# Last learned layer of a graph network: VectorE adds four of sixteen units onto others before TensorE sums twelve, and the vector products are one matmul, 96 rows deep

### Which function is being tuned?

```python
xs = concat([x[src, :8], x[dst, :8]])                        # 16 scalars of each edge
xv = concat([x[src, 8:].reshape(E,8,3), x[dst, 8:].reshape(E,8,3)])   # 16 vectors
h = sqrt(2) * relu(emb @ W1 / sqrt(10))                      # 16 hidden units of each edge
w = (h @ W2 / 4).reshape(E, 7, 16, 8)                        # 7 weight matrices of each edge
s_out = PW_S * (xs . wa_s + (xv . y1) . wb_s / sqrt(3))
g_out = PW_S * (xs . wa_g + (xv . y1) . wb_g / sqrt(3))
v_out = PW_V * (xs y1 . wc / sqrt(3) + xv . wd / sqrt(3) + (xv y2 W3J) . we)
edge = concat([G * tanh(s_out), G * tanh(g_out) * v_out]) * norm
out = segment_sum(edge, dst)
```

### Which lines change?

VectorE adds the last four units of `prod` onto the first four, once for each group, in place. TensorE sums the twelve that are left, one unit of each of four tiles at a time (192 columns), where it summed two units (384 columns); ScalarE writes these sums straight to their place in the message layout, and VectorE's addition of two partial sums is dropped. The transposed hidden units get 32 rows more (the first 32 of them once again), so that one matmul 96 rows deep makes the vector products where two of 64 rows did; this takes one more, narrow transpose for each tile, another sum of weight terms in `w_vec`, and four more loads of weights in the preparation.

```diff
-                            for r in range(0, 64, 16):
+                            for r in range(0, 96, 16):
                                 sp.dma_start(wv_f[r:r + 16, :], w2[:, 5 * KM:6 * KM]).then_inc(w2_in, 16)
                                 sp.dma_start(wv_e[r:r + 16, :], w2[:, 6 * KM:7 * KM]).then_inc(w2_in, 16)
...
-                        link(V.tensor_tensor(col(11), col(1), col(2), ALU.add))
+                        link(V.tensor_tensor(col(11), col(3), col(5), ALU.add))
...
                         link(V.tensor_scalar(wv_r[g], wv_b[0][g], col(10)[g], None, ALU.mult))
-                        link(V.scalar_tensor_tensor(w_vec[g, 0:KM], wv_b[1][g], col(3)[g], wv_r[g], ALU.mult, ALU.add))
-                        link(V.tensor_scalar(wv_r[g], wv_b[1][g], col(11)[g], None, ALU.mult))
-                        link(V.scalar_tensor_tensor(w_vec[g, KM:2 * KM], wv_b[2][g], col(0)[g], wv_r[g], ALU.mult, ALU.add))
+                        link(V.scalar_tensor_tensor(wv_r[g], wv_b[1][g], col(11)[g], wv_r[g], ALU.mult, ALU.add))
+                        link(V.scalar_tensor_tensor(w_vec[g, :], wv_b[2][g], col(4)[g], wv_r[g], ALU.mult, ALU.add))
...
+            ADDED = 4
+            KEPT = 16 - ADDED
...
-                p_both = p_t[:, 6 * 512:6 * 512 + 8 * COLS]
+                p_sum6 = p_t[:, 6 * 512:6 * 512 + 4 * COLS]
...
                                     nc.tensor.transpose(p_zt[64 * half:64 * half + 64, t * P:(t + 1) * P], zs[b][:, 4 * q + t, :], ident_h[:])
-                                last = nc.tensor.transpose(p_ht[:, t * P:(t + 1) * P], hs[b][:, 4 * q + t, :], ident_b[:])
+                                nc.tensor.transpose(p_ht[0:64, t * P:(t + 1) * P], hs[b][:, 4 * q + t, :], ident_b[:])
+                                last = nc.tensor.transpose(p_ht[64:96, t * P:(t + 1) * P], hs[b][:, 4 * q + t, 0:32], ident_b[:])
...
                                 nc.tensor.matmul(scalar_part(k, t), zt[q % 2][:, tile * P:(tile + 1) * P], w_terms[:], start=True, stop=True)
-                                nc.tensor.matmul(vector_part(k, t), h_of, w_vec[0:64, 0:P], start=True, stop=False)
-                                last = nc.tensor.matmul(vector_part(k, t), h_of, w_vec[0:64, P:2 * P], start=False, stop=True)
+                                last = nc.tensor.matmul(vector_part(k, t), h_of, w_vec[0:96, :], start=True, stop=True)
...
-                                pe.wait_ge(t_used, c * PRS + 2 * q + 2)
+                                pe.wait_ge(units_added, c * Q + q + 1)
                                 if q >= 1 or not first:
                                     pe.wait_ge(red_out, c * Q + q)
-                            for k in range(4 * part, 4 * part + 4, 2):
-                                last = nc.tensor.matmul(p_both, ident[:], prod[prod_buffer(b, q)][:, :, k:k + 2, :].rearrange("p t k w -> p t (k w)"),
-                                                        start=(k == 0), stop=(k == 14))
+                            for k in range(part * KEPT // 4, (part + 1) * KEPT // 4):
+                                last = nc.tensor.matmul(p_sum6, ident[:], prod[prod_buffer(b, q)][:, :, k, :],
+                                                        start=(k == 0), stop=(k == KEPT - 1))
...
-                        def summed(c, q, first=False):
+                        def summed(c, b, q):
                             act.wait_ge(red_made, c * Q + q + 1)
-                            if q >= 2 or not first:
-                                act.wait_ge(sums_added, c * Q + q - 1)
-                            A.activation(both[q % 2][:].rearrange("p t k f -> p (t k f)"), p_both, ACT.Copy).then_inc(red_out, 1)
+                            A.activation(out6[b][:, :, :, 4 * q:4 * q + 4].rearrange("p g w t -> p t (g w)"),
+                                         p_sum6.rearrange("p (t f) -> p t f", t=4), ACT.Copy).then_inc(red_out, 1)
...
-                        def added(c, b, q):
-
-                            v.wait_ge(red_out, c * Q + q + 1)
-                            into = out6[b][:, :, :, 4 * q:4 * q + 4].rearrange("p g w t -> p t (g w)")
-                            V.tensor_tensor(into, both[q % 2][:, :, 0, :], both[q % 2][:, :, 1, :], ALU.add).then_inc(sums_added, 1)
+                        def add_units(c, b, q):
+
+                            v.wait_ge(t_used, c * PRS + 2 * q + 2)
+                            of = prod[prod_buffer(b, q)]
+                            V.tensor_tensor(of[:, :, 0:ADDED, :], of[:, :, 0:ADDED, :], of[:, :, KEPT:16, :], ALU.add).then_inc(units_added, 1)
...
                                 pair(c, b, pr, first)
                                 if pr % 2 == 1:
-                                    if pr >= 5:
-                                        added(c, b, pr // 2 - 2)
-                                    elif not first:
-                                        added(c - 1, other, Q - 2 + pr // 2)
+                                    add_units(c, b, pr // 2)
```

More of the change, by code:

```diff
@@ L153, in gnn_kernel @@
         w_terms = keep("w_terms", [P, 3 * 16 * M], F16)
-        w_vec = keep("w_vec", [P, 2 * 16 * M], BF16)
+        w_vec = keep("w_vec", [P, 16 * M], BF16)
         w_unit = keep("w_unit", [P, 2])
@@ L817, in l0_pass @@
                 w_by = w_f.rearrange("p (k g w) -> p k g w", k=16, g=3)
-                W_LOADS = 4 * 6 + 4 * 2
+                W_LOADS = 4 * 6 + 6 * 2
                 KAP = math.sqrt(2.0) / math.sqrt(10.0) / 4.0
@@ L1043, in _ @@
                         link(V.tensor_scalar(w_by[:, :, 2, :], w_by[:, :, 2, :], col(9), None, ALU.mult))
-                        link(V.tensor_scalar(wv_f[0:64, :], wv_f[0:64, :], KAP * PW_V / math.sqrt(3.0), None, ALU.mult))
-                        link(V.scalar_tensor_tensor(wv_f[0:64, :], wv_e[0:64, :], -KAP * PW_V * math.sqrt(1.5) / 3.0, wv_f[0:64, :], ALU.mult, ALU.add))
+                        link(V.tensor_scalar(wv_f[0:96, :], wv_f[0:96, :], KAP * PW_V / math.sqrt(3.0), None, ALU.mult))
+                        link(V.scalar_tensor_tensor(wv_f[0:96, :], wv_e[0:96, :], -KAP * PW_V * math.sqrt(1.5) / 3.0, wv_f[0:96, :], ALU.mult, ALU.add))
                         link(V.tensor_reduce(col(12), w_f, AX.X, ALU.max))
@@ L1057, in _ @@
                         link(V.tensor_scalar(w_f, w_f, col(17), TOP, ALU.mult, ALU.mult))
-                        link(V.tensor_scalar(wv_f[0:64, :], wv_f[0:64, :], col(17)[0:64], TOP, ALU.mult, ALU.mult))
+                        link(V.tensor_scalar(wv_f[0:96, :], wv_f[0:96, :], col(17)[0:96], TOP, ALU.mult, ALU.mult))
                         link(V.tensor_copy(w_hi, w_f))
@@ L1065, in _ @@
                         link(V.tensor_scalar(w_terms[96:128, :], w_lo[96:128, :], 1.0 / LOW, None, ALU.mult))
-                        g = slice(0, 64)
+                        g = slice(0, 96)
                         link(V.tensor_copy(wv_b[0][g], wv_f[g]))
@@ L1792, in l2_pass @@
                 prod = [sb(f"prod{k}", [P, 4, 16, COLS]) for k in range(3)]
-                both = [sb(f"both{k}", [P, 4, 2, COLS]) for k in range(2)]
                 flat_sq = sq[:].rearrange("p j f -> p (j f)")
@@ L1797, in l2_pass @@
                 rest_h = spread[:, 0:CH * 16].rearrange("p (t k) -> p t k", k=16)
-                ht = [agg[0:64, COLS * CH + k * 2 * P:COLS * CH + (k + 1) * 2 * P].bitcast(BF16) for k in range(2)]
+                ht = [agg[0:96, COLS * CH + k * 2 * P:COLS * CH + (k + 1) * 2 * P].bitcast(BF16) for k in range(2)]
                 zt = [spread[:, CH * 48 + k * 2 * P:CH * 48 + (k + 1) * 2 * P].bitcast(F16) for k in range(2)]
@@ L1802, in l2_pass @@
                 p_z = ps("p_z", [P, 1024], F16)
-                p_zt, p_ht = p_z[:, 0:4 * P], p_z[0:64, 4 * P:8 * P].bitcast(BF16)
-                p_both = p_t[:, 6 * 512:6 * 512 + 8 * COLS]
+                p_zt, p_ht = p_z[:, 0:4 * P], p_z[0:96, 4 * P:8 * P].bitcast(BF16)
+                p_sum6 = p_t[:, 6 * 512:6 * 512 + 4 * COLS]
                 def scalar_part(k, t):
@@ L1825, in l2_pass @@
                 h_least = signal("h_least")
-                sums_added = signal("sums_added")
+                units_added = signal("units_added")
                 starts_in = signal("starts_in")
@@ L2054, in turn @@
                             A.activation(ht[q % 2], p_ht, ACT.Copy).then_inc(zt_ready, 1)
-                        def summed(c, q, first=False):
+                        def summed(c, b, q):
                             act.wait_ge(red_made, c * Q + q + 1)
-                            if q >= 2 or not first:
-                                act.wait_ge(sums_added, c * Q + q - 1)
-                            A.activation(both[q % 2][:].rearrange("p t k f -> p (t k f)"), p_both, ACT.Copy).then_inc(red_out, 1)
+                            A.activation(out6[b][:, :, :, 4 * q:4 * q + 4].rearrange("p g w t -> p t (g w)"),
+                                         p_sum6.rearrange("p (t f) -> p t f", t=4), ACT.Copy).then_inc(red_out, 1)
```

(12 more changed lines are left out.)

### Where does the old version spend its time?

One profiled execution on the slowest core, in us unless ns is written; L12 is line 12 of the kernel. 1 busy time (PEld: TensorE's weight loads), 2 busy tenths in 40 slices (PEclk: granted clock), 3 DMA queues, 4 the chain that ended last, 5 costly groups with the idle time before them and its releaser, 6 DMA issues. The chain is left out here.

```text
span 13387.1 us, 189765 instructions
## 1 busy us (share of the span) xinstructions
PE 6270.3 (47%) x80102; PEld 4655.2 (35%) x80102; DVE 4979.7 (37%) x5504; ACT 1964.3 (15%) x2675; POOL 7442.9 (56%) x7346
## 2 busy tenths in 40 slices
PE   1000000300000599999980000000599999999779
PEld 0000000300000499889970000000255555555478
DVE  4454555910000211111112323323477777777511
ACT  1111111000000000000001112111233333433200
POOL 5777776777777513030217777776765555554140
PEclk6555555555555799999985555555799999999889
DMA  4455453000000599889952111111111111111079
GB/s 175 164 168 189 164 172 127 0 0 0 0 0 0 201 367 360 336 303 356 361 211 42 36 42 42 39 39 23 27 33 32 32 32 32 32 32 32 32 271 342
DMA packets 506551, 1622.01 MB, mean 121 GB/s; under 512 B 223672, under 2 KB 305904, under 8 KB 414640
## 3 DMA queue, kind: packets, MB, share of 16 engines
q1 hardware_dynamic: 252800, 1371.89, 27.5%
q0 software_dynamic: 234368, 154.18, 6.5%
q10 hardware_dynamic: 18608, 84.35, 1.6%
HBM read 1262.46 MB, written 352.41 MB: 121 GB/s over the span
## 5 line engine op out<-in xcount | busy, mean ns | idle before, releaser
L204 POOL DMA_INDIRECT z_l<-table,idx_l x1568 | 1693.2, 1080 | 1200.9 <-DMA idx_l<-src_rows 707.0
L1996 PE MATMUL p_t<-prod,ident 128*128 128x384 f32 x6272 | 2239.6, 500 | 1.3 <-ACT both L2060 1.3
L204 POOL DMA_INDIRECT g_l<-table_l,idx_l x1568 | 1649.0, 1052 | 511.0 <-issue 501.1
L889 POOL DMA_INDIRECT adj<-worth,sq x1568 | 1546.1, 986 | 545.7 <-issue 509.7
L204 POOL DMA_INDIRECT g_gat<-table,idx_gat x1568 | 1479.3, 943 | 513.7 <-issue 499.5
L1996 PEld LDWEIGHTS p_t<-prod,ident 128*128 128x128 f32 x6272 | 1131.5, 190 | 705.9 <-issue 9.4
L1091 PE MATMUL p_h<-wd,emb_s 80*128 80x128 f32 x392 | 104.2, 444 | 2008.9 <-ACT hid L1147 1844.7
L1661 PE MATMUL pr<-diag,ones 128*128 128x256 f32 x2 | 1.2, 715 | 2110.0 <-DVE diag L1679 2110.0
L2268 DVE TENSOR_TENSOR prod<-p_t,h_l 128x768 f32<-128x768 f32 x784 | 745.2, 950 | 503.1 <-PE p_t L1986 319.7
L414 PE MATMUL pc_l<-spread,cross_lo 128*128 128x448 f32 x28 | 25.3, 1023 | 1842.4 <-DVE spread L418 1679.2
L1091 PEld LDWEIGHTS p_h<-wd,emb_s 80*128 80x128 f32 x392 | 87.8, 327 | 2025.1 <-ACT hid L1147 1852.9
(11 more groups left out here) (472 smaller groups left out, 11640.0 us busy)
## 6 DMA issues: line engine op xcount, KB each, us to landing
cells_cheb<-adj SPq DMA_DIRECT2D x560, 1344.0 KB
adj<-zeros SPq DMA_DIRECT2D x28, 7056.0 KB, 25.9
cells_l<-adj SPq DMA_DIRECT2D x140, 1344.0 KB
cells_cheb<-adj SPq DMA_DIRECT2D x56, 672.0 KB
gat_rows<-prod_gat ACTq DMA_DIRECT2D x28, 952.0 KB, 3.7
g_l<-table_l,idx_l POOLq DMA_INDIRECT x1568
start_rows<-zeros SPq DMA_DIRECT2D x28, 896.0 KB, 4.3
scanned_rows<-msg_l ACTq DMA_DIRECT2D x28, 896.0 KB
```

Of the source, the lines that this page charges most:

```text
L204: return pool.indirect_dma_start(out=dest, out_offset=None, in_=table_ap, in_offset=bass.IndirectOffsetOnAxis(ap=index, axis=0))
L889: pool.indirect_dma_start(out=adj, out_offset=bass.IndirectOffsetOnAxis(ap=cell[:, t:t + 1], axis=0), in_=worth_u[:, t:t + 1], in_offset=N ...
L1996: last = nc.tensor.matmul(p_both, ident[:], prod[prod_buffer(b, q)][:, :, k:k + 2, :].rearrange("p t k w -> p t (k w)"), start=(k == 0), s ...
```

### How long did it take before?

| | |
|---|---|
| time, median of 3 runs | 13395.14 us (13389.57 to 13416.09) |
| the profiled execution: time, span | 13388.95 us, 13387.1 us |
| mean granted TensorE clock over the span | 0.725 |
| PE busy, share of the span | 6270.3 us, 47% |
| DVE busy | 4979.7 us, 37% |
| ACT busy | 1964.3 us, 15% |
| POOL busy | 7442.9 us, 56% |

### What was predicted before the run?

TensorE was taken to set the pace, VectorE in the middle of each chunk: 6.35 us a group, 6.8 on average against 7.84, over 392 groups 408 us less, so 12985 us, 8 times in 10 between 12840 and 13150.

### Faster or slower?

The edit saved 2.6% of the run time.

The kernel takes 13053.7 us after the change (median of 4 runs, 13031.48 to 13068.63) against 13395.07 us before: a ratio of 0.9741, 95% interval 0.9723 to 0.9759, 341 us less.

What follows compares the result with a forecast made beforehand.

Steps and rivals of the forecast that it cites:

- the main cause: TensorE in the last learned layer: sums of 192 instead of 384 columns, 5.36 to 4.2 us a group.
- two terms of the sum: TensorE's work in a group: vector products 1.92 to about 1.4 us, transposes 0.56 to 0.75 us.
- the step from TensorE's own work to the average: Last learned layer: from 6.35 us a group to 6.8 us on average, because VectorE sets the pace mid-chunk.
- The vector products: TensorE, each group: one of two vector products per tile goes, 1.92 to about 1.4 us.
- The transposes: TensorE, each group: four more transposes on twelve take 0.56 to 0.75 us.
- TensorE's group: TensorE's sums, products and transposes for four tiles: together 6.35 us, where a group took 7.84 us.
- VectorE's load: VectorE, each group: 519 ns sum goes, about 0.95 us addition comes, 6.1 us in all; about 7 us mid-chunk.
- The upper bound of the range, 13150 us: Whole kernel: the time if the short matmuls saved only half of what their columns say.
- The way to a slower time that the prediction named: Waits for VectorE's additions lower TensorE's clock for a third of the stage: near 13750 us; slower 0.04.

### Why the prediction came out as it did

Forecast were 12985 us, 408 us less; measured were 13053.7 us, 341 us less, inside the range of 12840 to 13150. The direction and the main cause were right, two terms of the sum were mis-sized in opposite directions, and the step from TensorE's own work to the average named a cause that made up less than a third of the rest. That the total came out near is in part luck.

**The main cause is the shorter sums.** TensorE set the pace, and its sums of a group of four tiles fell from 5.36 to 4.06 us, for which the prediction had put 4.2. Over 392 groups that is 510 us of its work. With the sums changed alone, and the vector products left as before, the kernel took 13048.5 us, the same as the whole change within its interval (ratio to before 0.9738 and 0.9741).

**The vector products: forecast 1.4 us a group, measured 0.98 (before 1.92).** The prediction counted the matmul that goes. The trace of before also held gaps around the 64-row matmuls: the scalar products' matmul started 0.15 us behind the second of them and the first of them 0.26 us behind the 384 columns, where after the change, with 96 rows, the steps are 0.06 and 0.17 us. The products gained 0.94 us a group, 368 us of TensorE's time, where the forecast was 0.52 us.

**The transposes: forecast 0.75 us a group, measured 1.56.** This is the step that failed: the prediction scaled the 0.56 us of twelve transposes by their number, to 0.75 us for sixteen. Each tile's extra transpose is 32 columns wide and stands between 64-column ones, and every change of width left a gap of about 0.1 us. With the extra transposes 64 columns wide, and the rest of the change as it is, all sixteen took 0.57 us and the kernel 12915.1 us. The Trainium skill (TensorEngine Tiling (Array Packing), Key Properties) states that "Changing tiling mode (not just tile) drains the TensorE"; these runs agree, at 1.0 us for the seven more changes of width in a group. So one matmul 96 rows deep gained 0.94 us a group in the products and 0.05 in the sums that start behind them, and lost 1.00 in the transposes: with it changed alone, sums and additions left as before, the kernel took 13415.6 us, a ratio of 1.0013.

**TensorE's group: forecast 6.35 us, measured 6.60.** The products took 0.42 us less than forecast, the transposes 0.81 us more and the sums 0.14 us less, together 0.25 us more.

**VectorE's load: right in size, wrong in what it costs.** The addition took 958 ns (forecast 0.95 us), and VectorE was busy 434 of 500 us, 6.1 us a group as forecast. The prediction also had VectorE set a pace of about 7 us in the middle of each chunk, with little of it evened out. VectorE did fall that far behind: its additions started 7.2, 8.1 and 8.2 us apart from 10563.8 to 10587.3 us, and it was busy for 29.8 of the 30 us from 10560 on. But TensorE took 6.60 us a group until about 10585 us, and VectorE's lateness stopped it only at the end of the middle, for 4.0 us in two chunks. With the addition left out, which drops four of the sixteen units from the sums, these stops were gone and the kernel took 13021.0 us: it costs 33 us. With the transposes made cheap, so that TensorE's own work was 5.61 us a group, its waits for VectorE rose from 58.4 to 264.6 us, and the middle groups took 6.7 us: there VectorE does set the pace.

**What made the average 7.07 us a group is in the main the stop at the end of TensorE's loop.** Two chunks took 198.02 us, 13.2 us above TensorE's own work; before it was 2.1 us. At the end of its loop TensorE stood still for 4.3 us without a wait that the profile shows, and then worked about 7 us at a granted clock of 0.50 to 0.55, which took 7.3 us of the 13.2. VectorE's lateness in the middle of the chunks took 4.0 us, and 2.1 us is a wait for VectorE near the end of every second chunk that was there before. The prediction put 0.45 us a group on top of TensorE's 6.35, all of it for VectorE; measured were 0.47 on top of 6.60, of which VectorE's lateness is 0.14 and the loop's end 0.26. That the two figures agree is luck.

With a loop over four chunks in place of two, these stops fell from 12 to 5, as often as that loop branches back, and the kernel took 13006.7 us, 47 us less. The Trainium skill (Runtime: NRT & Kernel Launch, Instruction fetch mechanics) states that a taken branch whose target is not in the sequencer's window has to wait for a fetch. The runs show that the stop hangs on the branch; what is fetched in it they don't show.

The account nearly closes: (7.84 - 6.60) x 392 = 486 us less work of TensorE, less 12 stops of 7.3 us and 14 times 4.0 us, 144 us together, leave 342 us, where 341 were measured.

The upper bound of the range, 13150 us, was put down for short matmuls that save only half of what their columns say, and no sum led to it: half of the 1.34 us leaves TensorE a group of 6.84 us, which is 13003 us for TensorE alone and 13179 us with the 0.45 us for VectorE on top.

The way to a slower time that the prediction named, gaps in TensorE that bring its clock down, did occur, but mostly at the loop's end and for about 7 us in two chunks, not for a third of the layer. Why the same loop showed no such stop before stays open. It came with the shorter sums: with the vector products changed alone the profile shows no wait of that kind, with the sums changed alone 43.1 us of them. TensorE had 10 records of matmuls and weight loads in a microsecond before (2525 + 2526 in 500 us) and has 13.5 after, so that whatever lies ready ahead of the branch may be used up sooner. That is only argued.

### What carries over to other kernels?

Before a small matmul or transpose is added to TensorE's stream, look at whether its width and depth are those of its neighbours: here a needlessly wide transpose was free, and a narrow one cost 0.25 us for each tile. Where one engine sets the pace, take each of its stages from the starts in the timeline, gaps included, since a gap at a change of form goes with it. When the pace-setting engine gets faster, look at its loop's end: a stop that was hidden may come out there and bring the clock down with it.

### What did the runs show of the hardware that was not expected?

- Twelve transposes of 64 columns took 0.56 us, sixteen of 64 columns 0.57 us, and twelve of 64 with four of 32 columns among them 1.56 us.
- An f32 matmul of 192 columns against the identity came as two records of about 0.17 us each (12 in 2.05 us or 2.01 us), one of 384 columns as two of 0.335 us (8 in 2.68 us): half the columns took half the time, although each record has a weight load of its own (12 loads in 1.92 us at 10507.05 us, beside the matmuls).
- A stop of 4.3 us at the loop's branch was followed by about 7 us at the lower clock, so that its price was 7.3 us.
